# Layer 1's choice sorts scores in two halves; features normed by group of heads; VectorE copies gathered tokens

### Which function is being tuned?

```python
# layer 1, attention: features of q and k, normed over the 16 of each head
xn = (x - mu) / sqrt(var + LN_EPS) * gamma + beta
phi = concat([xn * xn * FEAT ** -0.5, xn[IU] * xn[JU] * (2 / FEAT) ** 0.5])
kv_cum = cumsum(phi_k[..., :, None] * v[..., None, :], axis=2)
y = einsum(phi_q, kv_cum) / (einsum(phi_q, cumsum(phi_k)) + EPS) @ Wo.T
# layer 1, experts
capacity = max(1, int(Sz * CAP_FACTOR / E) + 1)        # 129 of 512, E = 8
scores = softmax(x @ router_w.T)                       # 512 x 8
gate_vals, sel_idx = top_k(scores.T, capacity)         # by expert
h = gelu(x[sel_idx] @ w1 + b1)                         # hidden 512
out = zeros.at[sel_idx].add((h @ w2 + b2) * gate_vals)
```

### What does the change do?

- The scores are laid out as two halves of 256 tokens, one on partitions 0 to 7 and one on 32 to 39 (tiles 0, 1 and tiles 2, 3), and both are sorted at once: 17 maxima and 16 replacements over 256 elements. The 129th largest score is found by merging: the largest of the minima of pairs that add up to 129.
- The choice is then a comparison of each score with that limit; scores equal to it are ranked apart and fill the places that are free. The marks carry two columns for each expert, and the count has four more matmuls.
- The marks are turned at the end of group 2 instead of inside group 3, counted after the first two score units of group 3; the first turn of outputs goes behind the first gather.
- All four tiles' variances are inverted first, then the features are normed by group of heads (4 tiles x 2 blocks at a time), in an order of the weight's columns that puts a group's keys and queries side by side.
- ScalarE loads the table of Exp ahead and copies V; VectorE copies the gathered tokens.

```diff
+    ROUNDS = (min(CAPACITY, S // 2) + 7) // 8
-        LEFT = sb("LEFT", [E, S])
+        LEFT = sb("LEFT", [SLOT + E, S // 2])
+        TOPS = sb("TOPS", [SLOT + E, ROUNDS, 8])
...
             def turn_features(u):
-                if u == 0:
-                    pe.wait_ge(pj_normed, TILES)
+                if u % 2 == 0:
+                    pe.wait_ge(pj_normed, u // 2 + 1)
...
             def scores(k):
+                if k == 0:
+                    pe.wait_ge(pj_normed, GROUPS)
...
             def turn_outputs(g):
                 pe.wait_ge(nd_copied, g + 1)
-                if g == 1:
-                    pe.wait_ge(places_copied, 1)
-                elif g:
+                if g:
                     pe.wait_ge(divided, g)
                 else:
-                    pe.wait_ge(feats_out, 2 * GROUPS)
+                    pe.wait_ge(places_copied, 1)
...
             def turn_marks():
-                pe.wait_ge(taken, MARKED)
-                pe.wait_ge(divided, 1)
+                pe.wait_ge(taken, 1)
+                pe.wait_ge(feats_out, 2 * GROUPS)
                 for t in range(TILES):
-                    last = nc.tensor.transpose(PS[:, 5, t * E:(t + 1) * E], LEFT[:, cols(t)], ident[0:E, 0:E])
+                    last = nc.tensor.transpose(PS[:, 5, t * E:(t + 1) * E], OVER[:, cols(t)], ident[0:E, 0:E])
...
             def count_marks():
+                for t in range(TILES):
+                    nc.tensor.matmul(PS[:, 5, end:end + E], CR[:, 1, :], SELR[:, t, 0, :], start=(t == 0),
+                                     stop=False, skip_group_check=True)
...
                 scores(k)
                 scores(k + 1)
+                if g == GROUPS - 1:
+                    count_marks()
...
-                if g == GROUPS - 1:
-                    turn_marks()
                 scores(k + 2)
                 scores(k + 3)
...
-                if g == GROUPS - 1:
-                    count_marks()
...
                 if g == 2:
-                    turn_outputs(0)
-            turn_places()
+                    turn_marks()
+                if g == GROUPS - 1:
+                    turn_places()
             gather(0)
+            turn_outputs(0)
+            outputs(GROUPS - 1, 0)
+            gather(1)
+            outputs(GROUPS - 1, 1)
             turn_outputs(1)
-            gather(1)
-            outputs(GROUPS - 1, 0)
-            outputs(GROUPS - 1, 1)
             hidden(0)
+            outputs(GROUPS - 1, 2)
             turn_outputs(2)
-            outputs(GROUPS - 1, 2)
             outputs(GROUPS - 1, 3)
             gather(2)
...
+            nc.scalar.activation(WARM[:, 4:5], WARM[:, 0:1], ACT.Exp)
             act.wait_ge(shifted, 1)
             nc.scalar.activation(LG[:], LG[:], ACT.Exp).then_inc(expd, 1)
             features(0)
             features(1)
+            act.wait_ge(v_ready, 1)
+            act.wait_ge(cleared, 3)
+            nc.scalar.activation(V1[:, :, :, 0:HD].rearrange("p t h d -> p (t h) d"),
+                                 PS[:, 5, :].rearrange("p (c d) -> p c d", d=HD), ACT.Copy).then_inc(v_copied, 1)
...
-            copy_tokens(0)
-            copy_tokens(1)
             gelu(0)
             copy_outputs(GROUPS - 1)
-            copy_tokens(2)
...
+            def sort_halves():
+                for r in range(ROUNDS):
+                    chain(nc.vector.max(TOPS[:, r, :], LEFT[:]))
+                    if r + 1 < ROUNDS:
+                        chain(nc.vector.match_replace(LEFT[:], TOPS[:, r, :], LEFT[:], -1.0))
+            def copy_small(out, x):
+                return nc.vector.tensor_tensor(out, x, x, ALU.max)
+            def limit_of_choice():
+                for r in range(ROUNDS):
+                    last = copy_small(SECOND[:, ROUNDS - 1 - r, :], TOPS[SLOT:SLOT + E, r, :])
+                chain(last)
+                for i in range(8):
+                    last = copy_small(TURNED[:, :, 7 - i], SECOND[:, :, i])
+                chain(last)
+                pairs = CAPACITY - 1
+                first = TOPS[0:E, :, :].rearrange("p r i -> p (r i)")
+                second = TURNED[:].rearrange("p r i -> p (r i)")
+                nc.vector.tensor_tensor(BOTH[:, 0:pairs], first[:, 0:pairs], second[:, 8 * ROUNDS - pairs:8 * ROUNDS], ALU.min)
+                copy_small(BOTH[:, pairs:pairs + 1], first[:, pairs:pairs + 1])
+                chain(copy_small(BOTH[:, pairs + 1:pairs + 2], second[:, 8 * ROUNDS - 1 - pairs:8 * ROUNDS - pairs]))
+                chain(nc.vector.tensor_reduce(LIMIT[:], BOTH[:], AX.X, ALU.max))
+                dve.wait_ge(sct_copied, 1)
+                nc.vector.tensor_scalar(OVER[:], SCT[:], LIMIT[:], None, ALU.subtract).then_inc(taken, 1)
+            def marks():
+                dve.wait_ge(marks_turned, 1)
+                over = PS[:, 5, 0:TILES * E].rearrange("p (t e) -> p t e", e=E)
+                nc.vector.tensor_scalar(SELR[:, :, 0, :], over, 0.0, 1.0, ALU.is_gt, ALU.mult)
+                nc.vector.tensor_scalar(SELR[:, :, 1, :], over, 0.0, 1.0, ALU.is_equal, ALU.mult).then_inc(sel_ready, 1)
+                dve.wait_ge(cum_ready, 1)
...
+                nc.vector.tensor_tensor(PM[:], RANK[:, 0, :, :], RANK[:, 1, :, :], ALU.mult).then_inc(pm_ready, 1)
...
             for t in range(2, TILES):
-                invert_and_norm(t - 2)
+                invert(t - 2)
                 sum_squares(t)
+            invert(TILES - 2)
+            chain(invert(TILES - 1))
+            dve.wait_ge(cleared, 1)
+            norm(0)
             dve.wait_ge(logits, 1)
             chain(nc.vector.tensor_reduce(LX[:], lg, AX.X, ALU.max))
             nc.vector.tensor_tensor(LG[:], lg, wide, ALU.subtract).then_inc(shifted, 1)
-            invert_and_norm(TILES - 2)
-            invert_and_norm(TILES - 1)
+            for g in range(1, GROUPS):
+                norm(g)
...
             one_hot(1)
+            divide(0)
+            one_hot(2)
+            copy_tokens(0)
+            copy_tokens(1)
             divide(1)
-            one_hot(2)
             dve.wait_ge(places_copied, 1)
             dve.wait_ge(sct_copied, 1)
             nc.vector.scalar_tensor_tensor(GX[:], PLACES[:], float(CAPACITY), SCT[:], ALU.is_equal,
                                            ALU.mult).then_inc(tails_marked, 1)
+            copy_tokens(2)
             divide(2)
```

More of the change, by code:

```diff
@@ L115, in program @@
         EPS = sb("EPS", [P, 1])
-        WARM = sb("WARM", [P, 5])
+        WARM = sb("WARM", [P, 6])
         w_in = whole.enter_context(nc.semaphore("w_in"))
@@ L851, in layer1 @@
         LX = sb("LX", [P, TILES])
+        SPLIT = sb("SPLIT", [P, 2, 2, SLOT])
         VAR = sb("VAR", [P, TILES, 2 * H1])
         SCT = sb("SCT", [E, S])
-        LEFT = sb("LEFT", [E, S])
+        LEFT = sb("LEFT", [SLOT + E, S // 2])
+        TOPS = sb("TOPS", [SLOT + E, ROUNDS, 8])
+        SECOND = sb("SECOND", [E, ROUNDS, 8])
+        TURNED = sb("TURNED", [E, ROUNDS, 8])
+        BOTH = sb("BOTH", [E, CAPACITY + 1])
+        LIMIT = sb("LIMIT", [E, 1])
+        OVER = sb("OVER", [E, S])
+        FREE = sb("FREE", [P, E])
+        RANK = sb("RANK", [P, 2, TILES, E])
         PLACES = sb("PLACES", [E, S])
@@ L857, in layer1 @@
         YX = sb("YX", [E, D])
-        TOP = sb("TOP", [E, 8])
-        LAST = sb("LAST", [E, 8])
-        SELR = sb("SELR", [P, TILES, E], F32R)
+        SELR = sb("SELR", [P, TILES, 2, E], F32R)
         PM = sb("PM", [P, TILES, E])
@@ L884, in layer1 @@
         pos_in = [sem(f"pos_in{k}") for k in range(POS_RING)]
-        def block_of(u):
-            return (1 - u % 2) * GROUPS + u // 2
         def features_of(u):
@@ L931, in turn_features @@
                     last = nc.tensor.transpose(PS[:, feature_bank(u), cols(t)],
-                                               PN[:, t, block_of(u), :, :].rearrange("p h f -> p (h f)"), ident[:])
+                                               PN[:, t, u, :, :].rearrange("p h f -> p (h f)"), ident[:])
                 last.then_inc(feats_turned, 1)
@@ L990, in count_marks @@
                 pe.wait_ge(sel_ready, 1)
-                marks = SELR[:].rearrange("p t e -> p (t e)")
+                marks = SELR[:].rearrange("p t k e -> p (t k e)")
+                wide, end = 2 * E, 2 * E * TILES
+                for t in range(TILES):
+                    nc.tensor.matmul(PS[:, 5, end:end + E], CR[:, 1, :], SELR[:, t, 0, :], start=(t == 0),
+                                     stop=False, skip_group_check=True)
                 for k in range(1, TILES):
-                    nc.tensor.matmul(PS[:, 5, k * E:TILES * E], CR[:, 1, :], marks[:, 0:(TILES - k) * E], start=(k == 1),
+                    nc.tensor.matmul(PS[:, 5, k * wide:end], CR[:, 1, :], marks[:, 0:end - k * wide], start=False,
                                      stop=False, skip_group_check=True)
-                nc.tensor.matmul(PS[:, 5, 0:TILES * E], CR[:, 0, :], marks, start=False, stop=True,
```

(65 more changed lines are left out.)

### What does the profiler show before the change?

The page is one execution under the profiler, slowest core; times in us unless marked ns, Lnnn a source line. Parts: engine busy times, 40 slices in busy tenths (PEclk is TensorE's granted clock), DMA queues, the critical chain, the costliest instruction groups (busy, mean ns, idle before and its releaser), DMA issues.

```text
span 210.5 us, 4362 instructions; the slowest of 8 cores (209.3 to 210.5 us)
## 1 busy us (share of the span) xinstructions
PE 193.4 (92%) x1715; PEld 132.0 (63%) x1715; DVE 149.5 (71%) x271; ACT 133.8 (64%) x294; POOL 43.9 (21%) x53
## 2 busy tenths in 40 slices
PE   6988999989999999999998999968899888999994
PEld 6765675455574655637563576944555465899983
DVE  1767886698788787879686648889999959532321
ACT  2468857668776775867577651568799871663540
POOL 4090031000010100101010001902737859000000
PEclk9999999999999999999999999999999999999997
DMA  5999900000000000000000000000590003483001
GB/s 128 277 323 308 304 27 5 0 2 3 0 0 3 0 3 0 0 5 0 3 0 5 0 3 2 0 0 3 190 211 3 0 0 67 153 120 70 0 5 50
DMA packets 6245, 11.95 MB, mean 57 GB/s; under 512 B 832, under 2 KB 1344, under 8 KB 6224
## 3 DMA queue, kind: packets, MB, share of 16 engines
q1 hardware_dynamic: 6224, 11.66, 20.1%
HBM read 11.36 MB, written 0.29 MB: 55 GB/s over the span
## 4 chain that ended last, share of the span: by engine, by line
PE 58%; DVE 29%; ACT 5%; issue 3%; DMA 3%; SPq 0%; DVEq 0%; ACTq 0%
PE PS L389 13%; PE PS L346 8%; PE PS L362 7%; DVE LEFT L1263 6%; DVE TOP L1264 5%; PE PS L1027 3%; DMA WRAW<-w_qkv 3%; PE PS L1039 3%; PE PS L1055 3%; DVE NMAX L661 2%; PE PS L408 2%; PE PS L373 2%; DVE G L1298 2%; DVE QK L70 2%; PE PS L515 2%
## 5 line engine op out<-in xcount | busy, mean ns | idle before, releaser
L556 ACT ACTIVATE PR<-PS,NMAX 128x512 f32<-128x512 f32 x64 | 43.4, 685 | 24.2 <-DVE NMAX L661 24.1
L661 DVE TENSOR_REDUCE NMAX<-PS 128x2 f32<-128x1024 f32 x32 | 39.0, 1223 | 1.5 <-PE PS L346 0.2
L346 PE MATMUL PS<-QK 64*128 64x512 f32 x192 | 30.2, 418 | 0.6 <-DVE QK L70 0.6
L667 DVE COPY PT<-PS 128x512 f32<-128x512 f32 x32 | 22.0, 688 | 11.7 <-PE PS L362 11.7
L362 PEld LDWEIGHTS PS<-ident,PR 64*128 64x128 f32 x512 | 18.6, 138 | 17.5 <-issue 15.7
L1393 POOL TENSOR_TENSOR A<-A,causal 128x512 f32<-128x512 f32 x16 | 24.0, 1523 | 18.3 <-ACT A L1163 18.3
L389 PE MATMUL PS<-PT,V 128*64 128x512 f32 x112 | 27.3, 605 | 0.3 <-DVE X L750 0.3
L362 PE MATMUL PS<-ident,PR 64*128 64x64 f32 x512 | 22.7, 228 | 1.4 <-ACT RT L571 0.8
L313 POOL TENSOR_SCALAR RB<-RINV 128x512 f32<-128x512 f32 x8 | 4.9, 617 | 88.1 <-DVE RINV L675 88.1
L1163 ACT ACTIVATE A<-PS 128x768 f32<-128x768 f32 (+2 forms) x16 | 19.0, 1234 | 3.8 <-PE PS L946 3.6
L564 ACT ACTIVATE PT<-PS 128x512 f32<-128x512 f32 x32 | 19.2, 600 | 2.1 <-PE PS L362 2.1
(11 more groups left out here) (225 smaller groups left out, 344.5 us busy)
## 6 DMA issues: line engine op xcount, KB each, us to landing
W1F<-w SPq DMA_DIRECT2D x8, 256.0 KB, 10.3
W2F<-w SPq DMA_DIRECT2D x8, 256.0 KB, 10.3
GT<-gate_scratch SPq DMA_DIRECT2D x8, 256.0 KB, 5.8
POS<-place_scratch SPq DMA_DIRECT2D x8, 256.0 KB, 4.7
WRAW<-w_qkv SPq DMA_DIRECT2D x3, 512.0 KB, 7.2
WO<-w_o SPq DMA_DIRECT2D x1, 512.0 KB, 9.9
X<-x SPq DMA_DIRECT2D x1, 256.0 KB, 3.6
RAW<-w_qk SPq DMA_DIRECT2D x1, 256.0 KB, 10.1
```

Of the source, the lines that this page charges most:

```text
L346: last = nc.tensor.matmul(PS[:, 2 * (c % 2) + s, :], QK[half, r, 0, qp, cols(i)], QK[half, r, 1, kp, :], start=(qp == 1), stop=(kp == 1))
L556: last = nc.scalar.activation(PR[:, c % 2, s, :], PS[:, 2 * (c % 2) + s, :], ACT.Exp, bias=NMAX[:, c % 2, s:s + 1], accum_out=RSUM[:, c // ...
L661: nc.vector.tensor_reduce(NMAX[:, c % 2, :], PS[:, b:b + 2, :], AX.X, ALU.max, negate=True).then_inc(max_ready, 1)
L667: nc.vector.tensor_copy(turned_half(n, i, 0), PS[:, 4, :].rearrange("p (k q) -> p k q", q=DH)).then_inc(ta_copied, 1)
```

### What were the times without the change?

| what | value |
|---|---|
| time, median of 2 runs | 219.49 us (212.47 to 226.51) |
| time of the profiled execution | 212.17 us |
| its span on the slowest core | 210.5 us (all cores 209.3 to 210.5) |
| TensorE busy | 193.4 us (92%) |
| VectorE busy | 149.5 us (71%) |
| ScalarE busy | 133.8 us (64%) |
| GpSimd busy | 43.9 us (21%) |
| granted TensorE clock, by core | 0.994 to 1.0 of full speed |
| chain that ended last | TensorE 58%, VectorE 29%, ScalarE 5% |
| MAX8 on LEFT, 8x512, x16 | 10.9 us, 682 ns each |
| MATCH_REPLACE8 on LEFT, 8x512, x16 | 10.6 us, 662 ns each |

### What did the forecast say?

With the difference ready near 162 us, TensorE's own work was taken as the longer chain. Idle time of at most 3.2 us, less about 0.4 and 0.8, gave 2.0 us off 212.2 to 212.5: 210.3 us, range 207.6 to 212.6.

### Did it help?

The kernel now needs 4.1% more time.

| what | before | after |
|---|---|---|
| time, median | 212.68 us (10 runs) | 220.99 us (11 runs) |
| ratio after / before | | 1.0412, 95% interval 1.036 to 1.0463 |
| span of the profiled execution, slowest core | 210.5 us | 218.4 us |
| granted TensorE clock, by core | 0.994 to 1.0 | 0.973 to 0.977 |

The forecast was 210.3 us, in a range from 207.6 to 212.6.

A forecast was written before the change was run, and what follows sets the result against it.

The forecast's parts named there:

- The sort: VectorE's maxima and replacements: 33 operations on 256 fewer elements, some 0.45 us each, about 16 us instead of 25.
- The merge: VectorE, after the maxima: 25 small operations at 0.10 to 0.15 us plus about 1.2 us, 3.7 to 5 us.
- the small copy that the forecast leaned on: VectorE's one-element copy in the kernel before: its 0.15 us was taken as the fixed part of an operation.
- The strongest way to the other side: Small strided operations cost 0.25 us each, difference near 166, TensorE stands at the marks' turn: 214 us; slower by over 2% 0.07.
- TensorE's idle time: Waits of 0.95 us ahead of the first turn and 0.67, 0.94, 0.68 us for VectorE: 3.2 us at most.
- 0.4 for four more matmuls: TensorE's count of the marks: four more counting matmuls take about 0.4 us off the gain.
- a new wait: About 0.8 us lost: the first expert's hidden layer waits for token copies queued on VectorE behind the third one-hot.

### Why was the prediction wrong?

The main cause of the loss is that VectorE's operations with two inputs from SBUF were held up by GpSimd's masks. They made the choice's difference 5 us late, TensorE stood for 4.24 us at the turn of the marks, and for 10.2 us from the end of that stand on its granted clock was 0.50. With the small copies written as reductions with one input, and nothing else changed, the kernel took 212.17 us (0.996 of the kernel before) instead of 220.99 (1.041). With the copies left as they were and GpSimd's masks of two of the four groups cut to 128 x 8 elements, it took 0.996 of the kernel before as well. So the whole loss hangs on small copies and masks meeting.

- **The sort was sized right, with some luck in the sum.** The forecast took 0.45 us for an operation over 256 elements and some 16 us in all; it measured 0.43 and 0.49 us and 15.9 us. But 33 operations of 0.45 us add up to 14.9, not 16: the operations, with the gaps between them, came to 0.48 us each.
- **The merge was sized wrong, and this is the step that failed.** The forecast took 25 small operations at 0.10 to 0.15 us and 1.2 us for the rest, 3.7 to 5 us in all, and a difference ready near 162. The merge took 9.6 us and ended at 167.1. With the masks of two groups made small it took 3.6 us, so the price of the operations was right and 6.0 us were waiting. Waiting for GpSimd was no term of the forecast's sum. The price was taken from VectorE's own rows, without a look at what GpSimd does at that time: its masks ran from 156.3 to 161.3 and from 163.1 to 166.8 in the changed kernel. The kernel before has almost only maxima and replacements beside its masks of that time, and they are not held up: 0.42 us for a maximum in the changed kernel, with or without a mask beside it. The 0.15 us of the small copy that the forecast leaned on is a copy with one input: it ran beside a mask and was not held up either. The warning stood further on in the same trace: the product GX over 8 x 512 elements, with two inputs from SBUF, took 1.76 us beside a mask there and 0.67 in the changed kernel without one. The Trainium skill, "SBUF — State Buffer", section "Who interferes with whom", says that VectorE and GpSimd share a pair of ports as an exclusive lock, that an instruction with two SBUF inputs contends with a GpSimd instruction that reads SBUF, and that a tensor_reduce on this chip never does. The runs agree: a copy of 8 x 8 elements with two inputs took up to 1.25 us, the length of a mask, and 17 of them as reductions took 1.24 us together, beside the same masks.
- **The strongest way to the other side was named and then priced too low.** It said: small operations at 0.25 us each, a difference near 166, TensorE standing at the turn of the marks, 214 us. The 17 copies took 0.27 us on average, the difference came at 167.1, and TensorE stood for 4.24 us. That the average came near 0.25 was luck: the copies are not slow for being small and strided, most took 0.15 us and three waited for a whole mask. What was left out is the clock. From the end of the stand on the granted clock was 0.50 for 10.2 us. With the stand filled by 18 matmuls that nobody reads the clock stayed at 1.00 and the kernel took 215.55 us, so 5.4 of the 8.8 us between the changed kernel and the one with one-input copies are the clock, and 3.4 us the delay (4.6 and 4.7 by the spans of the profiled executions). The Trainium skill, "TensorE: Matmul & The Clock Gate", Part 1, puts the array's idle state at 1.2 GHz; the trace agrees with 0.50 at the end of the idle time.
- **The gain was there, but smaller than forecast.** The forecast had 3.2 us of TensorE's idle time, less 0.4 for four more matmuls and 0.8 for a new wait: 2.0 us. With one-input copies the kernel gains 0.4% (ratio 0.996, 95% interval 0.9925 to 0.9996, which barely leaves out 1; 0.9 us, and its profiled span is 1.4 us shorter). The first scores started 0.9 us earlier, counted from the same turn of the input (the waits of 0.95 and 0.66 us ahead of them went, and one of 0.84 us for the two halves of the experts' scores came), and the three stands of 0.67, 0.94 and 0.68 us were gone. The new waits behind that came to 1.2 us, and not where the forecast had them: the token copies on VectorE were ready in time. These are the waits of TensorE in the kernel with one-input copies (us in total, times, longest):

```profile
PE PS L967 <- ACT ND L1181: 0.7, 1, 0.7
PE PS L980 <- DVE YN L1330: 0.4, 1, 0.4
```

The first is ahead of the last group's outputs. ScalarE cannot clear that bank before the first outputs have been turned, and the change puts that turn behind the first gather. The counts of the marks take 1.00 us instead of 0.55. The sum 0.9 + 2.3 - 0.45 - 0.75 - 0.4 gives 1.6 us, near the 1.4 us of the spans. This split is read from the traces; no run takes these two waits away.

The place of the turn in TensorE's order is not a cure for the late difference: with the turn and the count put back inside the last group the kernel still took 220.05 us, because ranking operations with two inputs met the next masks (3.1 us for three of them) and TensorE stood for 3.1 and 1.3 us there.

### What carries over to other kernels?

Before small operations are moved onto an engine, look at what its neighbour runs in the same microseconds, and count how many inputs each operation reads from SBUF: an operation of 0.15 us costs the neighbour's whole instruction when it loses. Here the form that was never held up was a reduction over an axis of length 1. One input alone is no guarantee, as a subtraction of one value per row from a single tile was held up too (1.07 us instead of 0.47). And price a stand of TensorE of some 4 us at more than its length: here the work behind it ran at half clock, which cost about as much again as the stand (4.6 to 6.1 us), and matmuls that nobody reads were enough to avoid that.

### What did the runs show of the hardware that was not expected?

- After a stand of 4.24 us the clock stayed at 0.50 for 10.2 us (167.1 to 177.3) in which TensorE was busy almost without a gap. On the other seven cores it was 10.2 us too, but on core 2 it began inside the stand, at 164.0, and ended at 174.2. In the kernel before the same scores and outputs ran at 1.00, and they did so too behind the filled stand.
- Between masks that follow each other without a gap, VectorE gets in only for a moment: from 157.54 to 161.4 us only seven copies were done, three of them held for 1.25 us each, and the ten from 161.4 on took 0.15 us each.
- A subtraction of a scalar for each row over 8 x 512 elements, one input tile, from SBUF to SBUF, took 1.07 us beside a mask and 0.47 us without one. The Trainium skill, "SBUF — State Buffer", section "Who interferes with whom", names `tensor_scalar` among those that can take the shared pair, and this row agrees.
- Sorting 40 partitions (two halves) instead of 8 showed no price: a maximum took 0.42 us for 40 x 256 elements against 0.68 for 8 x 512, and the load of the 8 values ahead of a replacement took 0.08 us in both. No run sorts 8 x 256 elements, so a small price is not ruled out.
